# Experts sorted by token count on the chip: 96 slots for the first 22 positions, 64 slots for the other 42

### What is the reference?

```python
logits = x @ Wr                                  # 625 x 64
probs = softmax(logits); top_w, top_i = top_k(probs, 6)
gate = zeros(N, E) with top_w / sum(top_w) at top_i
for e in range(2):   shared += swiglu(x, sWg[e], sWu[e], sWd[e])
for e in range(64):  routed += swiglu(x, Wg[e], Wu[e], Wd[e]) * gate[:, e]
out = shared + routed + x                        # swiglu: silu(x@wg) * (x@wu) @ wd, all 512 x 512 f32
```

### What does the change do?

After the routing, the experts from 6 on are sorted by their token counts, most tokens first; experts 0 to 5 stay at positions 0 to 5, so that their weights can be loaded ahead. VectorE makes a rank for each expert and from the ranks a permutation matrix; TensorE transposes the slots and the gates, ScalarE copies them, and TensorE multiplies them, the counts and the numbers with that matrix. Positions 0 to 21 have 96 slots, positions 22 to 63 only the tile of 64. From position 6 on SyncE reads the number of the expert into a register and loads the weights by it. Extra tiles now start at more than 96 tokens in the first 22 positions and at more than 64 in the others. The shared units after the first two move from experts 0, 2, 4, ... 46 to 15, 17, ... 61. The core of the diff:

```diff
+    FIXED = 6
+    NBIG = 22
+    CAPS = [CAP] * NBIG + [BIG] * (E - NBIG)
...
+        WIDE = [HW if c > BIG else AW for c in CAPS]
-        unit_at = {2 * i: u for i, u in enumerate(units[GAP:])}
+        unit_at = {15 + 2 * i: u for i, u in enumerate(units[GAP:])}
...
-                sp.dma_start(ring[i % NR][:], experts[r][j]).then_inc(s_ring[i % NR], 16)
+                if j not in number:
+                    if j == FIXED:
+                        sp.wait_ge(s_sorted, 1)
+                    number[j] = sp.value_load(order[0:1, j:j + 1], min_val=0, max_val=E - 1)
+                sp.dma_start(ring[i % NR][:], experts[r][number[j]]).then_inc(s_ring[i % NR], 16)
...
+            def sort_keys():
+                link(v.tensor_scalar(key[:], cntb[0:E, :], float(E), None, ALU.mult))
+                link(v.memset(key[:, 0:FIXED], 1.0e6))
+                link(v.scalar_tensor_tensor(key[:], iotaAB[0:E, 0, 0:E], -1.0, key[:], ALU.mult, ALU.add))
+                link(v.tensor_tensor(keyd[:], key[:], ident[0:E, 0:E], ALU.mult))
+                link(v.tensor_reduce(kcol[:, 0:1], keyd[:], axis=AX.X, op=ALU.add))
+                link(v.tensor_scalar(keyd[:], key[:], kcol[:, 0:1], None, ALU.is_gt))
+                link(v.tensor_reduce(kcol[:, 1:2], keyd[:], axis=AX.X, op=ALU.add))
...
+                v.tensor_scalar(perm[:], iotaAB[0:E, 0, 0:E], kcol[:, 1:2], None, ALU.is_equal).then_inc(s_perm, 1)
...
+            def take_sorted():
+                dve.wait_ge(s_moved, 1)
+                link(v.tensor_copy(cntb[:], ps[:, 1, 256:256 + E]))
+                v.tensor_copy(orderB[:], ps[:, 1, 256 + E:256 + 2 * E])
+                v.tensor_copy(order[:], ps[0:1, 1, 256 + E:256 + 2 * E])
...
+                three_parts(ps[0:P, 2, 0:T * E].rearrange("p (t e) -> p t e", t=T)[:, :, FIXED:],
+                            FIXED).then_inc(s_sorted, 1)
...
+            act.wait_ge(s_srtT, 1)
+            sc.activation(slotT[:, 0:4 * P], ps[0:E, 0, 0:4 * P], ACT.Copy)
...
-                for a in range(2):
+                for a in range(2 if CAPS[e] > BIG else 1):
                     for t in range(T):
                         last = t_.matmul(ps[:, 7, 8 * a:8 * a + 5], onehot[e % 2][:, t, a, :], gid[:, t, e, :],
...
+            def sort_products():
+                pe.wait_ge(s_srtC, 1)
+                pe.wait_ge(s_perm, 3)
+                for i, lhs in enumerate((cntL, numL)):
+                    t_.matmul(ps[:, 1, 256 + i * E:256 + (i + 1) * E], lhs[:], perm[:], start=True, stop=True)
+                for bank, src in ((3, slotT), (2, gateT)):
+                    for t in range(T):
+                        last = t_.matmul(ps[0:P, bank, t * E:(t + 1) * E], src[:, t * P:(t + 1) * P], perm[:],
+                                         start=True, stop=True)
+                last.then_inc(s_moved, 1)
...
             for e in range(AHEAD):
                 slot_product(e)
-            x_transpose(0, 0, 16, CAP)
+                if e == 0:
+                    sort_transposes()
+                if e == 1:
+                    sort_products()
+            x_transpose(0, 0, 16, CAPS[0])
...
-                gate_up(0, xT[h], weights(0, j), s_g, CAP)
+                gate_up(0, xT[h], weights(0, j), s_g, CAPS[j])
+                if j == 0:
+                    pe.wait_ge(s_sorted, 1)
                 if j >= 1:
-                    h_transpose(j - 1, 1 - h, HW)
+                    h_transpose(j - 1, 1 - h, WIDE[j - 1])
...
-                gate_up(1, xT[h], weights(1, j), s_u, CAP)
+                gate_up(1, xT[h], weights(1, j), s_u, CAPS[j])
                 if j in unit_at:
                     unit(*unit_at[j])
                 if j >= 1:
-                    down(j - 1, weights(2, j - 1), HW)
+                    down(j - 1, weights(2, j - 1), WIDE[j - 1])
```

More of the change, by code:

```diff
@@ L133, in gnn_moe_kernel @@
         bshift = m("bshift", [128, KH + KD], f32)
-        ovrow = m("ovrow", [1, MAXOV + 1], i32)
+        ovrow = m("ovrow", [1, 2 * MAXOV + 1], i32)
+        order = m("order", [1, E], i32)
         lidx = m("lidx", [BIG, 1], i32)
@@ L158, in gnn_moe_kernel @@
         rsum = rAT.place("rsum", [P, 2, T], f32)
-        ocol = rAT.place("ocol", [MAXOV, 6], f32)
+        ocol = rAT.place("ocol", [MAXOV, 8], f32)
+        kcol = rAT.place("kcol", [E, 4], f32)
         rAT.rewind()
         hsT = rAT.place("hsT", [128, KD, NP], f32)
+        slotT, gateT = hsT[0:E, KD - 2, 0:N], hsT[0:E, KD - 1, 0:N]
         rAT.rewind()
@@ L187, in gnn_moe_kernel @@
         ysb = [rWin.place(f"ysb{i}", [CAP, D], f32) for i in range(2)]
+        perm = rWin.place("perm", [E, E], f32)
+        key = rWin.place("key", [E, E], f32)
+        keyd = rWin.place("keyd", [E, E], f32)
+        cntL = rWin.place("cntL", [E, 128], f32)
+        numL = rWin.place("numL", [E, 128], f32)
+        orderB = rWin.place("orderB", [128, E], f32)
         oh = rOh.place("oh", [P, CP, N], bf16)
@@ L207, in gnn_moe_kernel @@
         ones_f = m("ones_f", [MAXOV, 128], f32)
-        diag = rMisc.place("diag", [MAXOV, 2, MAXOV], f32)
+        diag = rMisc.place("diag", [MAXOV, 3, MAXOV], f32)
         offb = rMisc.place("offb", [128, MAXOV], f32)
@@ L242, in gnn_moe_kernel @@
         s_oneh, s_prep, s_idx = sem("slot_onehot"), sem("slot_product"), sem("index_ready")
+        s_srtT, s_srtC, s_perm, s_moved, s_sorted = (sem(n) for n in (
+            "slots_gates_T", "slots_gates_T_copied", "order_matrix", "columns_moved", "sorted"))
         s_ovc, s_ovB, s_ov = sem("extra_cols"), sem("extra_spread"), sem("extra_ready")
@@ L300, in _ @@
             done = (s_g, s_u, s_d)
+            number = {j: j for j in range(FIXED)}
             for i, (r, j) in enumerate(items):
@@ L312, in _ @@
                     sp.wait_ge(done[r0], j0 + 1)
-                sp.dma_start(ring[i % NR][:], experts[r][j]).then_inc(s_ring[i % NR], 16)
+                if j not in number:
[3 more added lines that the diff above has]
+                sp.dma_start(ring[i % NR][:], experts[r][number[j]]).then_inc(s_ring[i % NR], 16)
             sp.wait_ge(s_ov, 1)
-            total = sp.value_load(ovrow[0:1, MAXOV:MAXOV + 1], min_val=0, max_val=MAXOV)
+            total = sp.value_load(ovrow[0:1, 2 * MAXOV:2 * MAXOV + 1], min_val=0, max_val=MAXOV)
             with sp.If(total > 0):
                 with sp.Fori(0, total) as o:
-                    e = sp.value_load(ovrow[0:1, bass.ds(o, 1)], min_val=0, max_val=E - 1)
+                    e = sp.value_load(ovrow[0:1, bass.ds(o + MAXOV, 1)], min_val=0, max_val=E - 1)
                     sp.wait_ge(s_d, o + E)
@@ L383, in gather @@
                 pool.sem_inc(s_go, 1)
-                g.indirect_dma_start(out=xg[j % NX][:], out_offset=None, in_=x_tab,
-                                     in_offset=bass.IndirectOffsetOnAxis(ap=idx_sb[:, j:j + 1].bitcast(u32), axis=0)
+                g.indirect_dma_start(out=xg[j % NX][0:CAPS[j], :], out_offset=None, in_=x_tab,
+                                     in_offset=bass.IndirectOffsetOnAxis(ap=idx_sb[0:CAPS[j], j:j + 1].bitcast(u32), axis=0)
                                      ).then_inc(s_xg[j % NX], 16)
@@ L394, in scatter @@
                 pool.sem_inc(s_go, 1)
-                g.indirect_dma_start(out=out_tab[h], out_offset=bass.IndirectOffsetOnAxis(ap=idx_sb[:, j:j + 1].bitcast(u32), axis=0),
-                                     in_=ysb[h][:], in_offset=None, compute_op=ALU.add).then_inc(s_scat[h], 16)
+                g.indirect_dma_start(out=out_tab[h],
+                                     out_offset=bass.IndirectOffsetOnAxis(ap=idx_sb[0:CAPS[j], j:j + 1].bitcast(u32), axis=0),
+                                     in_=ysb[h][0:CAPS[j], :], in_offset=None, compute_op=ALU.add).then_inc(s_scat[h], 16)
             LAG = NX + 2
@@ L406, in _ @@
             pool.wait_ge(s_ov, 1)
-            total = pool.value_load(ovrow[0:1, MAXOV:MAXOV + 1], min_val=0, max_val=MAXOV)
+            total = pool.value_load(ovrow[0:1, 2 * MAXOV:2 * MAXOV + 1], min_val=0, max_val=MAXOV)
             with pool.If(total > 0):
@@ L527, in shared_silu @@
                     act.wait_ge(s_acc, 1)
+                if i == 4:
+                    act.wait_ge(s_moved, 1)
                 if i == NGU:
@@ L576, in _ @@
                 unit(*units[n])
-            x_copy(0, 0, CAP)
+            act.wait_ge(s_srtT, 1)
+            sc.activation(slotT[:, 0:4 * P], ps[0:E, 0, 0:4 * P], ACT.Copy)
+            sc.activation(slotT[:, 4 * P:N], ps[0:E, 1, 0:P], ACT.Copy)
+            sc.activation(gateT[:, 0:4 * P], ps[0:E, 2, 0:4 * P], ACT.Copy)
+            sc.activation(gateT[:, 4 * P:N], ps[0:E, 1, 128:128 + P], ACT.Copy).then_inc(s_srtC, 1)
+            x_copy(0, 0, CAPS[0])
             for j in range(E):
-                silu(j, j % 2, HW)
+                silu(j, j % 2, WIDE[j])
                 if j >= 1:
-                    h_copy(j - 1, HW)
+                    h_copy(j - 1, WIDE[j - 1])
                 if j + 1 < E:
```

(111 more changed lines are left out.)

### What does the profiler show before the change?

How to read it: one execution, slowest core, us unless ns; L and a number is a source line. 1 busy time by engine, 2 the same in 40 slices (tenths; PEclk the granted TensorE clock), 3 DMA queues, 4 the chain that set the end, 5 groups by cost and what they waited for, 6 DMA issues and landing times. The chain is left out here.

```text
span 984.5 us, 26366 instructions
## 1 busy us (share of the span) xinstructions
PE 897.8 (91%) x11472; PEld 612.8 (62%) x11472; DVE 315.2 (32%) x879; ACT 256.0 (26%) x670; POOL 200.0 (20%) x155
## 2 busy tenths in 40 slices
PE   1889999579999999999999999999999999999940
PEld 0568777466666666666666666666666666666630
DVE  6772253663332222232222222222223223231002
ACT  0111241221322233322222222223232233323320
POOL 4000000012222222223222222222222223232110
PEclk9999999678999999999999999999999999999985
DMA  6102940325979999999999899898999999999333
GB/s 227 50 1 85 387 149 21 95 94 185 289 261 298 300 334 354 322 306 314 351 306 304 283 315 305 289 292 295 309 312 306 312 329 362 364 359 368 84 59 122
DMA packets 124638, 248.47 MB, mean 252 GB/s; under 512 B 8261, under 2 KB 8297, under 8 KB 124526
## 3 DMA queue, kind: packets, MB, share of 16 engines
q1 hardware_dynamic: 107812, 213.88, 63.4%
q0 software_dynamic: 14528, 29.62, 12.3%
q10 hardware_dynamic: 2186, 3.30, 0.9%
HBM read 228.47 MB, written 18.29 MB: 251 GB/s over the span
## 5 line engine op out<-in xcount | busy, mean ns | idle before, releaser
L395 POOL DMA_INDIRECT out_tab<-ysb,idx_sb x64 | 92.7, 1449 | 451.4 <-ACT ysb L571 444.8
L1196 PE MATMUL ps<-ring,xT 128*64 128x256 f32 x1296 | 159.5, 389 | 0.6 <-ACT xT L550 0.6
L831 DVE TENSOR_REDUCE gates<-ps 128x2 f32<-128x6 f32 x64 | 10.5, 164 | 360.6 <-PE ps L1133 360.6
L384 POOL DMA_INDIRECT xg<-x_tab,idx_sb x64 | 94.9, 1483 | 120.8 <-DVE idx_sb L836 119.5
L567 ACT ACTIVATE ysb<-ps 64x256 f32<-64x256 f32 x64 | 24.2, 377 | 357.6 <-PE ps L1201 357.6
L1196 PEld LDWEIGHTS ps<-ring,xT 128*64 128x64 f32 x1296 | 86.5, 137 | 46.0 <-issue 9.5
L823 DVE TENSOR_TENSOR onehot<-iotaAB,slotv 125x1280 bf16<-125x1280 f32 x64 | 95.5, 1492 | 1.9
L1201 PE MATMUL ps<-ring,xT 128*32 128x128 f32 x2592 | 88.2, 277 | 0.0
L1201 PEld LDWEIGHTS ps<-ring,xT 128*32 128x32 f32 x2592 | 66.4, 110 | 31.6 <-issue 31.5
L1196 PE MATMUL ps<-ring,hTj 128*64 128x256 f32 x624 | 75.9, 385 | 0.0
L1196 PE MATMUL ps<-w,xT 128*64 128x256 f32 x608 | 74.0, 385 | 0.0
(11 more groups left out here) (217 smaller groups left out, 1067.3 us busy)
## 6 DMA issues: line engine op xcount, KB each, us to landing
ring<-in_L_ffn_Wg SPq DMA_DIRECT2D x41, 1024.0 KB
ring<-in_L_ffn_Wu SPq DMA_DIRECT2D x40, 1024.0 KB
ring<-in_L_ffn_Wd SPq DMA_DIRECT2D x39, 1024.0 KB
w<-in_L_ffn_Wd SPq DMA_DIRECT2D x20, 1024.0 KB
w<-in_L_ffn_Wg SPq DMA_DIRECT2D x19, 1024.0 KB
w<-in_L_ffn_Wu SPq DMA_DIRECT2D x19, 1024.0 KB
ring_x<-in_L_ffn_Wu SPq DMA_DIRECT2D x5, 1024.0 KB
ring_x<-in_L_ffn_Wd SPq DMA_DIRECT2D x5, 1024.0 KB
```

What stands on the lines that cost most here:

```text
L384: g.indirect_dma_start(out=xg[j % NX][:], out_offset=None, in_=x_tab, in_offset=bass.IndirectOffsetOnAxis(ap=idx_sb[:, j:j + 1].bitcast(u3 ...
L395: g.indirect_dma_start(out=out_tab[h], out_offset=bass.IndirectOffsetOnAxis(ap=idx_sb[:, j:j + 1].bitcast(u32), axis=0), in_=ysb[h][:], in ...
L831: v.tensor_reduce(gates[:, e, :], rows[:, :, 2:5], axis=AX.X, op=ALU.add)
L1196: last = t_.matmul(ps[h * BIG:(h + 1) * BIG, bank, 0:AW], big(k), w[:, k, h * AW:(h + 1) * AW], start=(k == 0), stop=(k == KD - 1))
```

### What were the times without the change?

| what | us |
|---|---|
| time, median of 3 runs (range) | 983.18 (980.41 to 984.51) |
| the profiled execution: its time / its span | 986.31 / 984.5 |
| TensorE busy (91% of the span) | 897.8 |
| first matmul of the first expert / last line of matmuls of the last expert | 222.78 / 947.79 (+ 1.08) |
| VectorE, ScalarE, GpSimd busy | 315.2, 256.0, 200.0 |
| DMA: moved 248.47 MB, mean | 252 GB/s |

### What was expected?

TensorE was taken to set the time through the 64 experts, with the weight stream possibly limiting the 64-slot ones: 983 - 143 (smaller tiles) + 7 (sort) + 11 (waiting for transfers) = 858 us, range 842 to 888 us.

### Faster or slower?

New time over old: 0.894, so faster.

The changed kernel takes 879.0 us (median of 4 runs, 878.18 to 880.21) against 983.28 us before: a ratio of 0.894, 95% interval 0.892 to 0.897. The forecast was 858 us in a range of 842 to 888: the direction and the range held, the middle was 21 us too low. The execution of the kernel before that was profiled took 986.31 us, 3 us above its median, so differences between the two traces come out a little larger than those between the medians.

A forecast was written before the change was run, and what follows sets the result against it.

The forecast's parts named there:

- The small tiles: At 42 positions, TensorE drops 3.03 us of 32-slot products and 0.4 us of transposes and slot products: 143 us less.
- The sort: Two added rounds of small operations between TensorE, ScalarE and VectorE ahead of the second expert: 7 us more.
- The limit of the transfers: 64-slot experts with units want about 400 GB/s; if 365 GB/s is the limit, TensorE waits 8 to 12 us.
- 350 + 8: Transfer time in us: about 38 of the 42 smaller experts at the transfers' rate, 350, plus the second shared set, 8.
- 9.2 us per expert: Transfer time of a 64-slot expert: 8.1 us for 3.15 MB of weights, about 1.0 us for 64 rows moved twice.
- The loads by a register: Reading the order by a register sits on the queue that waits for free slots anyway; no time was added.
- Overflow: Later positions holding over 64 tokens need extra tiles; six give the 143 us back, about 1,000 us; slower had chance 0.03.
- 25 us for each extra tile: Cost of each extra tile at an overflowing position: some 25 us of unhidden load, gather and products.

### Why was the prediction right in its range and 21 us low in its middle?

**The cause of the gain, outright.** 42 of the 64 experts do their three products for 64 slots instead of 96. By the trace such an expert takes 6.38 us of TensorE's time instead of 9.71 (a shared unit, a piece of the shared experts put between two products, not counted), and 42 x 3.33 is 140 us. The runs agree. The kernel before took 983.9 us beside them; with the sort in place but 96 slots everywhere it took 990.06 us; with 64 slots at the last 42 positions and a quarter of their weight bytes left out 853.72 us; with all the bytes 879.0 us. So the sort and what goes with it cost 6 us, the smaller tiles give 136 us, and the transfers take back 25 us. In these 136 us stand 3.4 us that the sort costs only where there are two sizes of experts (below); without them they are 140.

**The small tiles (right).** The forecast took 3.03 us for the 32-slot parts of three products and 0.4 us for transposes and slot products off each of 42 experts, 143 us. The trace has 140. The transposes and slot products still take 0.97 us of 1.04, where 0.64 were expected. The products save a little more than was said: the 16 matmuls for 64 slots are followed by the next work after 1.72 to 1.83 us, where it was 1.88 us ahead of a 32-slot part.

**The sort (right in size, in part at another place).** 7 us were estimated, all ahead of the second expert. The first expert starts 5.4 us later. Behind the up product of position 4 the delay is 7.7 us: the next work begins at 278.61 us, and in the kernel before at 279.72 us, of which 8.8 us are two shared units that no longer stand ahead of it. By the times of the runs it is 9.5 us (an estimate): 6.1 us with 96 slots everywhere (4.7 to 9.9 by the interval) and the 3.4 us that this run was spared. The place that was not foreseen is position 4. There TensorE waits for VectorE, which lists the extra tiles and now works through the counts twice, once for each size. The wait is 2.46 us, and the next 16 matmuls take 3.63 us instead of 1.95. Before, the wait was 1.04 us and the matmuls took 3.34 us, so only the difference is the sort's. The granted clock of 274 to 278 us is 0.57 of full speed, so most of that stretch ran at 1.2 GHz and not at 2.4. With 96 slots everywhere, and the counts worked through once, the wait was 0.8 us, the clock there 1.00 and the loss gone.

**The limit of the transfers (right in mechanism, mis-sized; this is the step that put the middle low).** The forecast said that 64-slot experts with a unit at every second position want about 400 GB/s, that a DMA share of 1.06 is a limit at 365 GB/s, and that 8 to 12 us of waiting follow; 11 us went into its sum. The rate of 363 to 366 GB/s and the share of 1.06 held from 500 to 800 us, but the price was 25.3 us: that much vanished when a quarter of the weight bytes from position 22 on was left out, and with it every wait for a landed weight. In the trace TensorE is idle for 19.8 us between 600 and 840 us, 18.9 of them waiting for weights to land. The same matmuls also count as 6.2 us longer than in the run with fewer bytes, among them a product at 628 us that ran slow behind a wait of 1.67 us (3.30 us instead of 1.95). Of the 21 us by which the middle was low, some 14 come from this term, 3 from the small tiles and 1 to 3 from the sort.

Where the size went wrong can be worked out from the rows (estimates, from the figures given with them). Position 22 starts at 463.8 us with the weights of 3.7 experts loaded or on their way; the forecast said some four. From there 115 loads of 1.05 MB, about 10.5 MB of rows and 3.1 MB of shared weights remain, 134 MB, and at 365 GB/s that is 368 us, where the forecast had 350 + 8. Its 9.2 us per expert was put together from the rate of weights alone (387 GB/s) and a share of time for rows; the bytes over the measured 365 GB/s give 9.3 us, and two experts took 18.5 us in the trace (699.12 to 717.66). Two things were left out. The stream does not reach its limit at once: between 460 and 470 us, with the ring full, it moved only 239 GB/s, which costs 3.5 us at 365 GB/s. And behind the last wait for a landed weight, which ends at 835.2 us, TensorE has 5.2 us of the last two experts still to do. 368, 3.5 and 5.2 us make 376.7 us, and the trace has 376.6 us from 463.8 us to the end. With a quarter of the bytes left out the same stretch took 351.6 us, with TensorE busy for 350.6 of them: 25 us less.

The Trainium skill's page "DMA: Bandwidth & Descriptors", section "Where 436 GB/s comes from", puts transfers between HBM and SBUF at about 358 GB/s per core, and its page "HBM Reference", section "Specifications (TRN2)", puts a core that streams alone at about 425. This kernel ran on one core, and its rows lie between the two: loads together with gathered and scattered rows stood at 364 to 366 GB/s for 300 us, and loads alone at 387 in the kernel before. The measurement decides.

**The loads by a register (right).** They were taken to cost nothing, since the queue waits anyway. With fixed addresses instead of the register the kernel took 878.98 us, against 879.0.

**Where the units stand (not priced in the forecast).** The change also moves the shared units from experts 0 to 46 to 15 to 61. The forecast reckoned with them at the late places and did not ask what they would cost at the early ones. With the units back at the early places the kernel took 899.5 us, so this part of the change is worth 20.5 us. TensorE's work is the same in both. A unit beside a 96-slot expert slows TensorE while the ring is full, and the transfers then lose bytes that they lack later: 293 GB/s instead of 322 over the first 222 us of the experts.

**Overflow (rightly held unlikely).** There were 64 gathers, 64 scatters and 192 loads of expert weights, three for each expert, so no position overflowed on this input. The forecast's 25 us for each extra tile was therefore measured by no run.

### What carries over to other kernels?

When the engine that sets the time is made faster, the next limit is read from the stage's own rows: bytes per step over the rate that the mixed stream has shown at its full share, not over the rate of the loads alone. To that come the start, where a full ring still holds the stream back, and the work behind the last load. A ring stores only as much lead as it has buffers, so work that needs few bytes belongs beside the steps that want the most bytes per time; moving 24 pieces of such work was worth 20.5 us here without changing the work. A DMA share of 1.06 alone does not tell that the stage waits for bytes: the kernel before showed it at 860 to 900 us with TensorE busy throughout. What told it here were the waits for landed weights, and with them a longer way from issue to landing (6 to 10 us, then 14 to 18) and issues on the load queue that grew from 0.37 us to several.

### What was not expected of the hardware?

- A full DMA share (1.05 and 1.06) stood for 387 GB/s with weight loads alone and for 365 GB/s with gathers and scatters beside them; the share alone does not tell what a stream can move. Why the mix is slower was not tried.
- A load by an expert number read from SBUF into a register cost 0.27 us for the read, and the load itself no more than one from a fixed address.
- The length of a wait alone did not tell whether the granted clock fell behind it. At position 4 a wait of 2.46 us was followed by 16 matmuls in 3.63 us, and one of 1.04 us in the kernel before by the same 16 in 3.34 us; 1.67 us at 627 us by 3.30 us, with the clock at 0.66 from 628 to 633 us. With the units at the early places, waits of 1.64 us (at 749 us) and 2.17 us (at 768 us) were followed by 16 matmuls in 1.95 us, with the clock at 1.00. What decides it was not tried.
